# A GroupNorm and linear-attention kernel in another layout: four row groups of 32 partitions, x transposed by VectorE, tiled fp32 products on TensorE

**Profile.** How to read it: one execution, slowest core, us unless ns; L and a number is a source line. 1 busy time by engine, 2 the same in 40 slices (tenths; PEclk the granted TensorE clock), 3 DMA queues, 4 the chain that set the end, 5 groups by cost and what they waited for, 6 DMA issues and landing times.

```text
span 1346.8 us, 18535 instructions
## 1 busy us (share of the span) xinstructions
PE 1285.9 (95%) x5892; PEld 870.4 (65%) x5892; DVE 1032.1 (77%) x1831; ACT 688.0 (51%) x1345; POOL 772.7 (57%) x979
## 2 busy tenths in 40 slices
PE   0999999999999999999999999999999999999996
PEld 0666767667676666667666676666667666676763
DVE  6385968869697795968779596895969779596756
ACT  0574555545455464555545455564555545455550
POOL 1475656646566565656646566565656646566570
PEclk9999999999999999999999999999999999999999
DMA  8332918549093672909458192763909458192426
GB/s 296 133 118 85 372 44 304 196 162 339 32 359 111 239 260 103 375 24 322 178 174 327 45 361 95 255 245 115 373 22 329 162 188 313 54 369 79 166 84 250
DMA packets 140497, 271.23 MB, mean 201 GB/s; under 512 B 8560, under 2 KB 8560, under 8 KB 140400
## 3 DMA queue, kind: packets, MB, share of 16 engines
q1 hardware_dynamic: 140400, 270.04, 55.5%
HBM read 135.79 MB, written 134.22 MB: 200 GB/s over the span
## 4 chain that ended last, share of the span: by engine, by line
PE 81%; DVE 12%; issue 2%; ACT 2%; SPq 1%; DMA 1%; POOL 1%; DVEq 0%; ACTq 0%; POOLq 0%
PE ps_qk L578 28%; PE ps_xT L590 13%; PE ps_ring L678 8%; PE ps_ring L674 8%; PE ps_S L620 7%; PE ps_S L621 7%; DVE bn L778 5%; PE ps_ring L647 4%; DVE q_shared L821 2%; PE ps_kT L606 2%; DVE xT_lo L837 2%; ACT xT_hi L495 1%; DVE mv L791 1%; PE ps_ring L632 1%; DVE kT_hl L829 1%
## 5 line engine op out<-in xcount | busy, mean ns | idle before, releaser
L401 POOL TENSOR_TENSOR xT_lo<-xT_whole,xT_hi 128x512 fp32r<-128x512 f32 x240 | 308.6, 1286 | 448.2 <-ACT xT_whole L502 446.2
L495 ACT ACTIVATE xT_hi<-ps_xT 128x512 fp32r<-128x512 f32 x512 | 305.6, 597 | 453.2 <-PE ps_S L621 419.2
L578 PE MATMUL ps_qk<-X,W_fold 128*128 128x512 f32 x1024 | 522.4, 597 | 1.2 <-POOL W_fold L365 1.2
L590 PEld LDWEIGHTS ps_xT<-identity,X 128*128 128x128 f32 x2048 | 254.6, 141 | 252.8 <-issue 228.4
L383 POOL TENSOR_SCALAR X<-X,scale_a,beta 128x512 f32<-128x512 f32 x512 | 390.6, 774 | 5.3 <-POOL scale_a L370 5.0
L880 DVE TENSOR_TENSOR X<-ps_ring,X 128x512 f32<-128x512 f32 x496 | 324.1, 682 | 48.9 <-PE ps_ring L678 47.7
L778 DVE BATCH_NORM_STATS2 bn<-X 128x6 f32<-128x512 f32 x512 | 323.5, 679 | 4.6 <-DMA X<-in_x_dram 3.8
L590 PE MATMUL ps_xT<-identity,X 128*128 128x128 f32 x2048 | 309.5, 274 | 3.3 <-DVE xT_lo L837 3.0
L837 DVE TENSOR_TENSOR xT_lo<-ps_xT,xT_hi 128x512 fp32r<-128x512 f32 x272 | 185.3, 681 | 130.8 <-ACT xT_hi L495 130.3
L620 PE MATMUL ps_S<-xT_hi,kT_hl 128*128 128x512 f32 x512 | 231.3, 452 | 2.8 <-DVE kT_hl L829 2.7
L578 PEld LDWEIGHTS ps_qk<-X,W_fold 128*128 128x128 f32 x1024 | 187.7, 190 | 50.9 <-issue 15.9
(11 more groups left out here) (82 smaller groups left out, 879.0 us busy)
## 6 DMA issues: line engine op xcount, KB each, us to landing
X<-in_x_dram SPq DMA_DIRECT2D x256, 512.0 KB, 6.0
out_dram<-X SPq DMA_DIRECT2D x256, 512.0 KB, 4.6
X<-in_L_conv_Wv_dram SPq DMA_DIRECT2D x1, 1024.0 KB, 12.8
xT_whole<-in_L_conv_bv_dram SPq DMA_DIRECT2D x1, 256.0 KB, 7.6
X<-in_L_conv_Wq_dram SPq DMA_DIRECT2D x1, 128.0 KB, 2.6
X<-in_L_conv_Wk_dram SPq DMA_DIRECT2D x1, 128.0 KB, 2.7
b_raw<-in_L_conv_bq_dram SPq DMA_DIRECT2D x1, 0.2 KB, 6.2
b_raw<-in_L_conv_bk_dram SPq DMA_DIRECT2D x1, 0.2 KB, 6.7
```

What stands on the lines that cost most here:

```text
L401: nc.gpsimd.tensor_tensor(xT_lo[:, j, :], xT_whole[:, :], xT_hi[:, j, :].bitcast(f32), ALU.subtract).then_inc(s_xTlo[BY_POOL], 1)
L495: nc.scalar.activation(xT_hi[:, s % CHUNKS, :], ps_xT[s % 2][:, :], ACT.Copy).then_inc(s_xThi, 1)
L578: mm = nc.tensor.matmul(ps_qk[t % 2][:, :], W_fold[parity][:, c, :], X[parity][:, c, t * TN:(t + 1) * TN], start=(c == 0), stop=(c == CC - 1))
L590: last = nc.tensor.transpose(ps_xT[s % 2][:, c * P:(c + 1) * P], X[parity][:, c, s * P:(s + 1) * P], identity[:, :])
```

**Timings so far.**

| what | before |
|---|---|
| median of 3 runs (lowest to highest) | 1345.61 us (1345.12 to 1346.4) |
| the profiled execution's own time | 1348.55 us |
| span of its records | 1346.8 us |
| TensorE matmuls (PE) busy | 1285.9 us, 95% |
| VectorE (DVE) busy | 1032.1 us, 77% |
| ScalarE (ACT) busy | 688.0 us, 51% |
| GpSimd (POOL) busy | 772.7 us, 57% |
| granted TensorE clock | 0.999 of full speed |
| DMA | 271.23 MB, 201 GB/s on average |
| chain that ended last, by engine | PE 81%, DVE 12%, issue 2%, ACT 2% |

**Computes.**

```python
# x: (16, 512, 64, 64) float32; Wq, Wk: (64, 512); Wv: (512, 512); gamma: (1,)
def conv(x, Wq, bq, Wk, bk, Wv, bv, gamma):      # x here is group-normalised
    xf = x.reshape(b, c, h * w)
    q = jnp.einsum('bcn,dc->bdn', xf, Wq) + bq[None, :, None]
    k = jnp.einsum('bcn,dc->bdn', xf, Wk) + bk[None, :, None]
    v = jnp.einsum('bcn,oc->bon', xf, Wv) + bv[None, :, None]
    vk = jnp.einsum('bcn,bdn->bcd', v, k)
    out = jnp.einsum('bcd,bdn->bcn', vk, q)
    return gamma * out.reshape(x.shape) + x

out = x + conv(group_norm(x, G=32, eps=1e-5), Wq, bq, Wk, bk, Wv, bv, gamma)
```

**Patch.** X is held as [128, 16, 1024]: partition 32r + j, group g and column n are channel 32g + j and pixel 1024r + n. A half is 512 of the 1024 columns. The projection runs as four products of 32 rows by 128 columns, one for each quarter of the pixels, into four banks; the sums as two products of 128 rows by 64 columns; the output as eight products of 64 rows by 32 columns. All are fp32; the high and low halves and their subtractions are gone. VectorE transposes x in 32 by 32 blocks. The order of the work is written anew on every engine.

```diff
-                mm = nc.tensor.matmul(ps_qk[t % 2][:, :], W_fold[parity][:, c, :],
-                                      X[parity][:, c, t * TN:(t + 1) * TN], start=(c == 0), stop=(c == CC - 1))
...
-                for c in range(CC):
-                    last = nc.tensor.transpose(ps_xT[s % 2][:, c * P:(c + 1) * P],
-                                               X[parity][:, c, s * P:(s + 1) * P], identity[:, :])
-                last.then_inc(s_xT, 1)
...
-                nc.tensor.matmul(ps_S[:, :], kT_hl[t % 2][:, j, :], xT_hi[:, j, :], start=(s == 0), stop=False)
-                nc.tensor.matmul(ps_S[:, :], kT_hl[t % 2][:, j, :], xT_lo[:, j, :], start=False,
-                                 stop=(s == STEPS - 1)).then_inc(s_S, 1)
...
-                nc.tensor.matmul(bank[:, :], VK_hi[:, c * P:(c + 1) * P], q, start=True, stop=False)
...
-                nc.tensor.matmul(bank[:, :], VK_lo[:, c * P:(c + 1) * P], q, start=False, stop=True)\
...
-                nc.vector.tensor_tensor(xT_lo[:, j, :], ps_xT[s % 2][:, :], xT_hi[:, j, :].bitcast(f32),
-                                        ALU.subtract).then_inc(s_xTlo[BY_DVE], 1)
...
+        X = [sb(f"X{i}", [P, G, QN]) for i in range(2)]
+        ps_p = pb("ps_p", [P, R, TN])
+        ps_ring = pb("ps_ring", [P, HALVES, TN])
+        ps_misc = pb("ps_misc", [P, TN])
...
+        def out_banks(p, g):
+            if p == IMAGES - 1 and g % 3:
+                return ps_p[:, 2 * (g % 3 - 1):2 * (g % 3), :]
+            return ps_ring[:, :, :]
+        @block.gpsimd
...
+            def fold(p, b):
+                a = scale_a[p % 2][:, batch(b)]
+                pool.wait_ge(s_taken, MISC["var", p, b] + 1)
+                nc.gpsimd.tensor_tensor(a, gvar[:, batch(b)], minus_half[:, :], ALU.pow).then_inc(s_pow, 1)
+                pool.wait_ge(s_pow, p * BATCHES + b + 1)
+                if b == 0:
+                    at_least(pool, s_proj, R * half_no(p, 0))
+                for g in range(b * BATCH, (b + 1) * BATCH):
+                    nc.gpsimd.tensor_scalar(W_fold[:, g, :], W_four[:, g, :], scale_a[p % 2][:, g:g + 1], 1.0,
+                                            ALU.mult, ALU.mult).then_inc(s_fold, 1)
+                nc.gpsimd.tensor_tensor(beta[p % 2][:, batch(b)], a, neg_mean[p % 2][:, batch(b)], ALU.mult)
+                nc.gpsimd.tensor_scalar(scale_a1[p % 2][:, batch(b)], a, 1.0, 1.0, ALU.mult, ALU.add)\
+                    .then_inc(s_table, 1)
...
+        @block.scalar
...
+            def k_out(p, h, e):
+                if e == 0:
+                    act.wait_ge(s_proj, R * (half_no(p, h) + 1))
+                    if (p, h) != (0, 0):
+                        before = ("kT", p, 0) if h else ("kT", p - 1, 1)
+                        act.wait_ge(s_misc, MISC[(*before, FILLS - 1)] + 1)
+                k = ps_p[D:P, :, e * TN // 2:(e + 1) * TN // 2].rearrange("d r (i l) -> d r i l", l=Q)
+                to = k_rows[e * D:(e + 1) * D, :, :].rearrange("d i (r l) -> d r i l", l=Q)
+                nc.scalar.activation(to, k, ACT.Identity, bias=b_fold[D:P, :]).then_inc(s_k, 1)
+            def q_out(p, h):
+                at_least(act, s_ring, R * HALVES * G * (p - 1))
+                nc.scalar.activation(q_rows[p % 2][h * D:(h + 1) * D, :, :], ps_p[0:D, :, :], ACT.Identity,
+                                     bias=b_fold[0:D, :]).then_inc(s_q, 1)
+            def sum_taken(p):
+                act.wait_ge(s_S, 2 * pair_no(p + 1, 0, 0))
+                nc.scalar.activation(ST[:, :], ps_S[:, :], ACT.Copy).then_inc(s_ST, 1)
...
+        @block.tensor
...
+            def project(p, h, g):
+                if g == 0:
+                    at_least(pe, s_k, 2 * half_no(p, h))
+                    at_least(pe, s_q, half_no(p, h))
+                if h == 0:
+                    pe.wait_ge(s_fold, p * G + g + 1)
+                for r in range(R):
+                    mm = nc.tensor.matmul(ps_p[:, r, :], W_fold[r * Q:(r + 1) * Q, g, :],
+                                          X[p % 2][r * Q:(r + 1) * Q, g, h * TN:(h + 1) * TN],
+                                          start=(g == 0), stop=(g == G - 1), tile_position=(r * Q, 0))
+                    if g == G - 1:
+                        mm.then_inc(s_proj, 1)
+            def sum_pair(p, h, i):
+                n = pair_no(p, h, i)
+                if i % FILL == 0:
+                    pe.wait_ge(s_taken, MISC["kT", p, h, i // FILL] + 1)
+                if (h, i) == (0, 0):
+                    at_least(pe, s_ST, p)
+                pe.wait_ge(s_tr, n + 1)
+                k = kT[fill_no(p, h, i // FILL) % KTS]
+                for e in range(2):
+                    nc.tensor.matmul(ps_S[e * D:(e + 1) * D, :], k[:, i % FILL, e * D:(e + 1) * D],
+                                     xT[n % XTS][:, e, :], start=((h, i) == (0, 0)),
+                                     stop=((h, i) == (HALVES - 1, EACH - 1)), tile_position=(0, e * D))\
+                        .then_inc(s_S, 1)
+            def output(p, g):
+                if g == 0:
+                    pe.wait_ge(s_VK, p + 1)
+                    pe.wait_ge(s_q, half_no(p + 1, 0))
+                if g >= out_depth(p):
+                    pe.wait_ge(s_done, p * G + g - out_depth(p) + 1)
+                banks = out_banks(p, g)
+                for r in range(R):
+                    for h in range(HALVES):
+                        nc.tensor.matmul(banks[r * Q:(r + 1) * Q, h, :],
+                                         VK[h * D:(h + 1) * D, g * Q:(g + 1) * Q],
+                                         q_rows[p % 2][h * D:(h + 1) * D, r, :], start=True, stop=True,
+                                         tile_position=(h * D, r * Q)).then_inc(s_ring, 1)
...
+            for p in range(IMAGES + 1):
+                first, tail = p == 0, p == IMAGES
+                if not first:
+                    transpose_k(p - 1, 1, 0)
+                for j in range(4):
+                    if not first:
+                        for i in range(2 * j, 2 * j + 2):
+                            sum_pair(p - 1, 1, i)
+                        if j == 0:
+                            transpose_k(p - 1, 1, 1)
+                    if not tail:
+                        for g in range(2 * j, 2 * j + 2):
+                            project(p, 0, g)
+                        if j == 0:
+                            mean_product(p, 2)
+                        if j == 1:
+                            variance_product(p, 2)
+                        if j == 3:
+                            mean_product(p, 3)
+                if not tail:
+                    for g in range(8, 10):
+                        project(p, 0, g)
+                if not first:
+                    transpose_sum(p - 1)
+                if not tail:
+                    variance_product(p, 3)
+                    for g in range(10, 14):
+                        project(p, 0, g)
+                    channel_product(p)
+                    for g in range(14, 16):
+                        project(p, 0, g)
+                    bias_product(p)
+                for t in range(CC):
+                    if not first:
+                        product_vk(p - 1, t)
+                    if t == 0 and not tail:
+                        ksum_product(p)
+                    if first:
+                        transpose_wv(t)
+                if not tail:
+                    transpose_k(p, 0, 0)
+                for s in range(SLOTS):
+                    if not tail and s < G:
+                        project(p, 1, s)
+                    if not first and s > 0:
+                        output(p - 1, s - 1)
+                    if not tail:
+                        if s == 1:
+                            transpose_k(p, 0, 1)
+                        if s % 2:
+                            sum_pair(p, 0, s // 2)
+                    if p + 1 < IMAGES:
+                        if s in (11, 15):
+                            mean_product(p + 1, (s - 11) // 4)
+                        if s in (12, 16):
+                            variance_product(p + 1, (s - 12) // 4)
...
+        @block.vector
...
+            def statistics(p, g):
+                dve.wait_ge(s_x[p % 2][g], (p // 2 + 1) * 16)
+                if p > 0 and g % BATCH == 0:
+                    dve.wait_ge(s_e2, (p - 1) * BATCHES + g // BATCH + 1)
+                for h in range(HALVES):
+                    last = nc.vector.bn_stats(bn[:, g, h, :], X[p % 2][:, g, h * TN:(h + 1) * TN])
+                last.then_inc(s_bn, 1)
+            def transpose_pair(p, h, i):
+                n = pair_no(p, h, i)
+                at_least(dve, s_S, 2 * (n - XTS + 1))
+                xs = X[p % 2][:, :, h * TN:(h + 1) * TN].rearrange("p g (e i l) -> p i e g l", e=2, l=Q)[:, i]
+                nc.vector.transpose(xT[n % XTS][:, :, :].rearrange("p e (g j) -> p e g j", j=Q), xs)\
+                    .then_inc(s_tr, 1)
+            def result(p, g):
```

(254 more changed lines are left out.)

692 lines of the change are left out of this document (199 added, 493 removed).

**After the run.** Slower: a run takes 127.0% more time than it did.

The changed kernel takes 3056.49 us (median of 4 runs, 3054.55 to 3059.6) against 1346.01 us for the kernel before on the same chip. The ratio is 2.2701, with a 95% interval of 2.2659 to 2.2742: slower, by 1710 us.

What follows compares the result with a forecast made beforehand. TensorE and VectorE were both put at 65 us a period; 8 us of waits and tiling switches made 73 us, and 15 x 73 plus 125 us at the ends gave 1220 us, between 1120 and 1430.

Steps and rivals of the forecast that it cites:

- the tiles of a group run side by side: TensorE's tiled products: the four, two or eight tiles of a group overlap, so a group costs one product, 0.86 us.
- The strongest way to the other side: TensorE: tiles overlap half as well, projection and output cost 41 us more, period 114 us, time 1835 us; slower overall 0.31.
- VectorE's sum: VectorE per image: statistics 21.7 us, additions at most 21.8 us, transposes of x 21.8 us, together 65 us.
- the statistics did not wait for TensorE: Forecast's contrary reading of the kernel before: VectorE's additions and statistics wait for TensorE's chain, with room to spare.
- TensorE's sum: TensorE per image: projection 27.5, sums and output 13.8 each, VK 3.4, k's transposes and small products 7; some 65 us.
- the 7 us allowed for them: TensorE per image: an estimated 7 us for k's transposes and small products.
- Projection, sums and output: TensorE groups per image: 32 for projection, 27.5 us; 16 each for sums and output, 13.8 us each.
- The waits: Per period, 8 us for projection banks to empty, output alternating with VectorE's additions on one bank pair, and switches of tiling.

**Why the prediction was wrong.**

The prediction was 1220 us, 1120 to 1430, with faster at 0.66; the kernel takes 3056 us.

- The step that failed is one that the sum did not have: it weighed TensorE against VectorE and left the transfers as they were. The main cause of the 3056 us is that every load and store of a 512 KB chunk runs on 4 of the 16 DMA engines, because its DRAM pattern has the four pixel quarters outermost. A kernel with these transfers alone, and no arithmetic, moved 102 GB/s in loads and 105 GB/s in stores at a busy share of 0.25 and 0.26; the same bytes with 128 rows outermost moved 373 and 406 GB/s, and with an outermost extent of 2 only 52 GB/s. When the changed kernel's transfers were put in DRAM's order of address, with all work of the engines kept (pixels then sit on other partitions, so only the time counts), the time fell from 3056.5 to 1543.8 us: 88% of the loss. With the addresses left as they were and each transfer split into four of 32 rows, which use all 16 engines, the time fell to 1637.1 us. The packet counts say the same: one small packet for each engine of each transfer, 4 in the changed kernel and 16 with the transfers in order of address (512 transfers, 6144 more such packets).
- The Trainium skill states this rule (DMA: Bandwidth & Descriptors, section on why a DMA increments its semaphore by 16 and not by 1): the number of engines is the largest up to 16 that divides the slowest extent of both access patterns, so 4 here, and they are the lowest-numbered ones. The shares of 0.25 and 0.13 agree. So does the rate of 52 GB/s where transfers of extent 2 followed each other without a wait: on different engines they would have shared the work. The page of the kernel before had 270 MB at 55.5% of 16 engines; on four engines that is an estimated 222% of the old span, a bound that belonged beside those of TensorE and VectorE.
- From there the wait spread over the engines: VectorE's statistics waited 1539 us for loads, the additions stood behind them in VectorE's order, and TensorE's output waited 714 us for the additions, since a single pair of banks takes it. The granted clock fell to 0.61 in a stretch where TensorE was busy for 69 of 133 us. That fall is a consequence: with the transfers spread, the same products ran at a granted clock of 0.953.
- That the tiles of a group run side by side was right in the main. On the chain, with the transfers in order of address, a projection group of four products took 0.96 us in an unbroken run of them, a sum group of two 0.94 us, and an output group of eight 1.02 us, or up to 1.35 us where VectorE waits for its end, against 0.86 us for one product of full size before. The strongest way to the other side, tiles that overlap by half and 1835 us, did not happen; the kernel became slower for a reason that was not on the list.
- VectorE's sum held: with the transfers in order of address its transposes took 1.23 us and its additions 1.22 us where at most 1.36 us had been put, and it was busy 58.6 us in a period against 65 us forecast. One reading was wrong without effect on the sum: in the kernel before, the statistics did not wait for TensorE, as the prediction says; of their 4.6 us of idle time, 3.8 us ended with a load.
- TensorE's sum was too low, and by itself that would have turned the sign. It was put at 65 us a period, and with the transfers in order of address TensorE was busy 85.2 us in a period of 94.4 us, against 73 us forecast and 80.5 us before. The products that make means and variances, only four columns wide, are the largest single miss: 8.3 us an image, more than the 7 us allowed for them, k's transposes and the like together. They are 64 records an image, and the kernel before had 4, some 0.7 us. The rest is mostly the groups, each somewhat over 0.86 us, and a stretch at a granted clock of 0.68. Projection, sums and output were busy 34.3, 18.1 and 17.4 us where 27.5, 13.8 and 13.8 us had been put, but these figures hold pipeline ends that overlap: the projection of the kernel before, 28 us by the same 0.86 us, was busy 33.4 us. The waits, forecast at 8 us, came close: 9.2 us in which TensorE was not busy.

So even with full transfers the layout took 1.146 times the time before (1.1443 to 1.1482). Of the 14 us more per image, 5.7 us are TensorE's work and 8.2 us its waits (busy 85.2 of 94.4 us, against 79.5 of 80.5 us before), as the trace shows; no run divided that further.

**What to carry to other kernels.**

Before a new layout's engines are added up, write down the outermost extent of every large transfer in DRAM. An extent of 4 used a quarter of the 16 DMA engines here, one of 2 an eighth, and 32 or 128 all of them. The share that a transfer can use is a bound like any other, here 271 MB at 105 GB/s, or some 2580 us. A DMA busy share that stood flat at a simple fraction (0.25, 0.13) while everything waited for loads meant few engines, not little work. If the order can't be changed, splitting a transfer into several with a larger outermost extent brings most of it back (3056 to 1637 us here), but it costs issues (four times as many, at 0.42 us or more each on SyncE's queue) and rate: transfers of 32 partitions and 128 KB ran at 228 to 270 GB/s, not at 373 to 406.

**What the runs showed of the hardware that was not expected.**

- Transfers that cover only 32 partitions, four in turn for a chunk, kept all 16 engines busy (share 1.00 and 0.93) and still moved 228 GB/s in loads and 270 GB/s in stores, where a transfer over 128 partitions with the same 4 KB rows moved 373 and 406 GB/s. The two forms also differ in the size of a transfer (128 against 512 KB) and in the order of their rows in DRAM, and which of these holds the engines was not tried.
- An issue on SyncE's queue, 0.3 to 0.6 us when the queue is free, mostly took 4.8 us while transfers ran on four engines. A chunk of 512 KB at 105 GB/s takes 5.0 us, so the issues went at the pace of the transfers; what held them was not tried.
- Products of 128 rows and only 4 columns in fp32 cost some 0.98 us for a group of eight records, about as much as a group of four tiled products of 512 columns (0.96 us); the weight loads of such a group took 0.97 us.
